# Graph attention layer: a reordered prologue with h0 turned with only its mean off, and the last half of head 0's row spread in float32r from diagonals

## The edit

- Mean only: DVE sums x with a reduction, and DVE and ACT take only the mean off (`centre`); the moments are taken later, off that path. `h0_t` is then without the factor of each token, which is put on afterwards: on the scores where DVE copies them out of PSUM, on the values by a new `v_scale` = v times factor, and on `y` in 8 ACT operations in place of one.
- Order of the prologue: `h0` is turned in pairs of tiles, each as soon as DVE or ACT has it; the score weights are made in two parts, the second last; the first 2 heads of `fp` are loaded ahead of the second half of `fc_t`; the relu of the second half of `h0_t` goes from DVE to ACT; 2 + 2 fewer warm-up products.
- Key maximum and query column: `k_diag` is gone, PE takes `k_max` broadcast against the identity; head 0's query column is made first, in one DVE operation, and the other heads' later.
- Head 0: the first tile is filled in two pieces of 256 columns, and PE begins after the first. The last half of the row is spread, ahead of tile 6 in place of tile 4, by two float32r products of 512 columns of ones with diagonals (8 ACT operations), in place of four float32 products (8 passes).

```diff
-WARM_UP = (18, 4)
+WARM_UP = (16, 2)
...
+            fc_cols, fp_cols = (buf.rearrange("p h d -> p (h d)") for buf in (fc_t, fp))
+            sp.dma_start(half(fc_cols, 0), half(fc_t_in, 0)).then_inc(fc_loaded[0], 16)
+            sp.dma_start(fp_cols[:, 0:2 * D], fp_in[:, 0:2 * D]).then_inc(fp_loaded[0], 16)
+            sp.dma_start(half(fc_cols, 1), half(fc_t_in, 1)).then_inc(fc_loaded[1], 16)
+            sp.dma_start(fp_cols[:, 2 * D:], fp_in[:, 2 * D:]).then_inc(fp_loaded[1], 16)
...
-                    pe.wait_ge(ln[0]["s_mv"], 1)
+                    pe.wait_ge(ln_shift_ready, 1)
                 pe.matmul(block(slot_b, 0), ones[:, :], ones[:, :], start=True, stop=True)
 
-            def turn_h0(part):
-                pe.wait_ge(ln[0]["s_out"], part + 1)
-                pe.wait_ge(h0_act_ready, part + 1)
-                for t in range(*LN_PARTS[0][part]):
+            def turn_h0(pair):
+                part, by_act = pair // 2, pair % 2
+                pe.wait_ge(h0_act_ready if by_act else ln[0]["s_out"], part + 1)
+                for t in (2 * pair, 2 * pair + 1):
                     last = pe.transpose(block(slot_b, t), h0[:, t, :], ident)
-                last.then_inc(h0_turned, 1)
+                if by_act:
+                    last.then_inc(h0_turned, 1)
...
-            def spread_rows(i):
-
+            def spread_first_rows():
                 pe.wait_ge(r_col_ready, 1)
-                if i == 1:
-                    pe.wait_ge(values_ready, T)
                 for t in range(T // 2):
-                    column = r_col[:, 0, i * T // 2 + t:i * T // 2 + t + 1]
-                    last = pe.matmul(block(r0_ps[i], t), column.to_broadcast([P, P]), ident, start=True, stop=True)
+                    last = pe.matmul(block(r0_ps[0], t), r_col[:, 0, t:t + 1].to_broadcast([P, P]), ident, start=True, stop=True)
                 last.then_inc(r0_product, 1)
 
+            def spread_last_rows():
+                pe.wait_ge(values_ready, T)
+                pe.wait_ge(diag_ready, 1)
+                pe.matmul(r0_ps[1], ones_r[:, :], diag_hi, start=True, stop=False)
+                pe.matmul(r0_ps[1], ones_r[:, :], diag_lo, start=False, stop=True).then_inc(r0_product, 1)
+
+            def score_weights(part):
+                pe.wait_ge(fc_loaded[part], 16)
+                for h in range(part * H // 2, (part + 1) * H // 2):
+                    last = pe.matmul(w_kq_ps[:, h, :], fc_t[:, h, :], vecs[:, 0:KQ_WIDE], start=True, stop=True)
+                last.then_inc(kq_product, 1)
+
             pe.wait_ge(vecs_loaded[0], 16)
-            for h in range(H):
-                if h % (H // 2) == 0:
-                    pe.wait_ge(fc_loaded[h // (H // 2)], 16)
-                last = pe.matmul(w_kq_ps[:, h, :], fc_t[:, h, :], vecs[:, 0:KQ_WIDE], start=True, stop=True)
-            last.then_inc(kq_product, 1)
             turn_h0(0)
+            turn_h0(1)
+            score_weights(0)
+            turn_h0(2)
+            first_value_weights()
+            turn_h0(3)
+            score_weights(1)
             score_bias()
-            first_value_weights()
-            turn_h0(1)
             pe.wait_ge(w_kq_ready, 1)
             pe.wait_ge(w_val_ready, 1)
-            pe.wait_ge(b_sum_ready, 1)
             for t in range(T):
                 if t % (T // 2) == 0:
                     pe.wait_ge(h0_t_ready[t // (T // 2)], 1)
                 scores_and_values(t)
-            other_value_weights(2, 6)
+            other_value_weights(2, 5)
             pe.wait_ge(k_part_ready, 1)
             pe.transpose(kt_ps, k_part[:, :], ident).then_inc(k_part_turned, 1)
-            other_value_weights(6, H)
-            pe.wait_ge(k_diag_ready, 1)
-            pe.matmul(km_ps, ones[0:H, :], k_diag[:, :], start=True, stop=True).then_inc(k_max_spread, 1)
+            other_value_weights(5, H)
+            pe.wait_ge(k_max_ready, 1)
+            pe.matmul(km_ps, k_max[:, :].to_broadcast([H, P]), ident[0:H, 0:H], start=True, stop=True).then_inc(k_max_spread, 1)
...
-                    pe.wait_ge(tile_filled, T * j + t + 1)
+                    if j + t == 0:
+                        pe.wait_ge(first_cols_filled, 1)
+                    else:
+                        pe.wait_ge(tile_filled, T * j + t + 1)
                     for work in side.get(t, ()):
                         work()
                     scores = ring[:, tile_slot(j, t), :]
                     for i in range(end - first):
+                        if j + t == 0 and i == 2:
+                            pe.wait_ge(tile_filled, 1)
...
+                    attend(j, {4: [turn_query_rows], 6: [spread_last_rows]} if j == 0 else {})
...
-                    last = act.activation(h0[:, t, :], x_in[:, t, :], ACT.Identity, bias=ln_shift[:, t:t + 1],
-                                          scale=ln[0]["rstd"][:, t:t + 1])
+                    last = act.activation(h0[:, t, :], x_in[:, t, :], ACT.Identity, bias=ln_shift[:, t:t + 1])
                 last.then_inc(h0_act_ready, 1)
-            act.wait_ge(kq_product, 1)
-            copy(w_kq.rearrange("p (i h) -> p h i", i=2), w_kq_ps[:, :, 0:2]).then_inc(w_kq_ready, 1)
             act.wait_ge(h0_turned, 1)
             act.activation(half(h0_t, 0), half(slot_b, 0), ACT.Relu).then_inc(h0_t_ready[0], 1)
             act.wait_ge(w_product, 1)
             copy(w_val[:, 0:2, :].rearrange("p h d -> p (h d)"), w_first_ps).then_inc(w_val_ready, 1)
+            act.wait_ge(h0_turned, 2)
+            act.activation(half(h0_t, 1), half(slot_b, 1), ACT.Relu).then_inc(h0_t_ready[1], 1)
+            act.wait_ge(kq_product, 2)
+            copy(w_kq.rearrange("p (i h) -> p h i", i=2), w_kq_ps[:, :, 0:2]).then_inc(w_kq_ready, 1)
...
-            act.wait_ge(q_ready, 1)
-            act.activation(r_col[:, :, :], r_col[:, :, :], ACT.Exp, scale=-HALF_SPAN).then_inc(r_half_ready, 1)
-            act.wait_ge(r_half_ready, 1)
-            act.activation(r_col[:, :, :], r_col[:, :, :], ACT.Square, scale=HALF_C).then_inc(r_col_ready, 1)
+            def query_columns(n, heads):
+                act.wait_ge(q_ready, n)
+                act.activation(r_col[:, heads, :], r_col[:, heads, :], ACT.Exp, scale=-HALF_SPAN).then_inc(r_half_ready, 1)
+                act.wait_ge(r_half_ready, n)
+                act.activation(r_col[:, heads, :], r_col[:, heads, :], ACT.Square, scale=HALF_C).then_inc(r_col_ready, 1)
+
+            query_columns(1, slice(0, 1))
...
+                    if h == 0 and t == 1:
+                        copy(r0_hi[:, :], r_col[:, 0, T // 2:T]).then_inc(r0_hi_ready, 1)
+                        copy(ones_r[:, :], ones[:, :])
+                    if h == 0 and t == 3:
+                        query_columns(2, slice(1, H))
                     if t == 0:
                         copy(values[h][:, :, D:W], v_col[:, :, h:h + 1])
+                        act.wait_ge(v_scale_ready, 1)
                     act.activation(values[h][:, t, 0:D], first_values(t) if h == 0 else block(slot_b, t), ACT.Copy,
-                                   scale=v_col[:, t, h:h + 1]).then_inc(values_ready, 1)
+                                   scale=v_scale[:, t, h:h + 1]).then_inc(values_ready, 1)
...
+            def diagonals():
+                for cols, buf in ((r0_hi, diag_hi), (r0_lo, diag_lo)):
+                    if buf is diag_lo:
+                        act.wait_ge(r0_split, 1)
+                    for t in range(T // 2):
+                        last = act.activation(block(buf, t), ident, ACT.Copy, scale=cols[:, t:t + 1].bitcast(F32))
+                last.then_inc(diag_ready, 1)
+
             scale_values(0)
+            diagonals()
             store_query_rows()
             scale_values(1)
+            act.wait_ge(r0_product, 2)
             copy(h0_hi, h0_t[:, :]).then_inc(h0_hi_ready, 1)
             for k in range(-1, H - 2):
                 if k >= 0:
...
                 else:
                     act.wait_ge(ln[0]["s_out"], 2)
                     act.wait_ge(h0_act_ready, 2)
-                    act.activation(y[:, :, :], h0[:, :, :], ACT.Relu).then_inc(y_ready, 1)
+                    act.wait_ge(ln[0]["s_rstd"], 2)
+                    for t in range(T):
+                        last = act.activation(y[:, t, :], h0[:, t, :], ACT.Relu, scale=ln[0]["rstd"][:, t:t + 1])
+                    last.then_inc(y_ready, 1)
...
-                if layer == 0:
-                    b = (a + b) // 2
-                    dve.scalar_tensor_tensor(out=ln_shift[:, b:b + 2], in0=s["mv"][:, b:b + 2, 0], scalar=-1.0,
-                                             in1=s["rstd"][:, b:b + 2], op0=ALU.mult, op1=ALU.mult)\
-                       .then_inc(ln_shift_ready, 1)
                 for t in range(a, b):
                     last = dve.tensor_scalar(dst[:, t, :], src[:, t, :], s["mv"][:, t, 0:1], s["rstd"][:, t:t + 1],
                                              ALU.subtract, ALU.mult)
```

(102 more changed lines are left out.)

## What the kernel has to compute

```python
# x (8, 1024, 128) float32, adj (8, 1024, 1024) of zeros and ones, 8 heads of 128
h = maximum(layernorm(x), 0)                      # (x - mean) / sqrt(var + 1e-5)
feat = (h @ fc_w + fc_b).reshape(bs, n, 8, 128).transpose(0, 2, 1, 3)
q, k = feat @ q_w + q_b, feat @ k_w + k_b
attn = softmax(leaky_relu(q + k.T + (1 - adj) * -1e9, 0.01))
x = x + sigmoid((attn @ feat).reshape(...) @ fp_w + fp_b + h)
# a second layer follows, untouched by the change: layernorm, relu, a 17 tap convolution,
# a Gaussian kernel over all pairs, a GRU cell
```

## Baseline

| | before |
|---|---|
| time, median of 3 runs | 202.02 us (202.02 to 202.05) |
| profiled execution, its time and the span of its slowest core (core 1) | 203.01 us, 201.2 us |
| span of cores 0, 2, 3, 4, 5, 6, 7 | 199.3, 200.0, 200.0, 199.9, 200.2, 200.0, 200.2 us |
| mean granted PE clock, core 1 / core 3 | 0.992 / 1.000 |
| busy on core 1: PE, DVE, ACT, POOL | 97%, 85%, 34%, 7% |
| chain that ended last: share of PE / of DMA | 92% / 4% |
| DVE, one tile of 128x1024 (row, `p_col`, `adj_t`), mean | 1042 ns |
| `adj_t` loads: 4, 1 MB each, median from issue to landing | 15.6 us |

### One profiled run, no edit

How to read it: one execution, slowest core, us unless ns; L and a number is a source line. 1 busy time by engine, 2 the same in 40 slices (tenths; PEclk the granted TensorE clock), 3 DMA queues, 4 the chain that set the end, 5 groups by cost and what they waited for, 6 DMA issues and landing times.

```text
span 201.2 us, 3894 instructions; the slowest of 8 cores (199.3 to 201.2 us)
## 1 busy us (share of the span) xinstructions
PE 195.2 (97%) x1567; PEld 188.6 (94%) x1567; DVE 170.7 (85%) x340; ACT 68.9 (34%) x151; POOL 14.8 (7%) x22
## 2 busy tenths in 40 slices
PE   8899999999999999999999999999999999999992
PEld 8898899999999999999999999999989899987892
DVE  1613989999999999999999988768879799999585
ACT  2325381310220032160040040001764895973441
POOL 0600000090000000000000023000202000000000
PEclk9969999999999999999999999999999999999999
DMA  6799419803030300300300000000111011000003
GB/s 166 206 315 334 171 18 237 337 7 104 0 107 0 80 28 0 107 0 10 98 2 0 3 0 0 3 0 0 23 25 20 9 20 18 0 0 0 0 0 104
DMA packets 8160, 12.85 MB, mean 64 GB/s; under 512 B 5008, under 2 KB 5840, under 8 KB 7504
## 3 DMA queue, kind: packets, MB, share of 16 engines
q1 hardware_dynamic: 7920, 12.32, 21.5%
q10 hardware_dynamic: 224, 0.30, 0.4%
HBM read 11.53 MB, written 0.56 MB: 60 GB/s over the span
## 4 chain that ended last, share of the span: by engine, by line
PE 92%; DMA 4%; ACT 2%; DVE 1%; SPq 1%; issue 0%
PE banks L544 57%; PE banks L592 9%; PE banks L644 5%; PE banks L662 4%; DMA fc_t<-in_fc_t 4%; PE banks L706 2%; PE banks L633 2%; PE banks L466 1%; PE banks L465 1%; PE banks L467 1%; PE banks L446 1%; PE banks L569 1%; PE banks L562 1%; PE banks L426 1%; ACT values L751 1%; PE banks L484 1%
## 5 line engine op out<-in xcount | busy, mean ns | idle before, releaser
L544 PE MATMUL banks<-values,ring 128*128 128x129 f32 x1024 | 116.0, 275 | 0.3 <-ACT values L751 0.3
L544 PEld LDWEIGHTS banks<-values,ring 128*128 128x128 f32 x1024 | 115.2, 192 | 0.5 <-issue 0.5
L1004 DVE SCALAR_TENSOR_TENSOR ring<-r_row,p_col,adj_t 128x1024 f32<-128x1024 f32 (+2 forms) x72 | 70.7, 1042 | 4.4 <-PE banks L544 4.3
L763 ACT ACTIVATE values<-banks,v_col 128x128 f32<-128x128 f32 x48 | 13.0, 382 | 31.2 <-PE banks L467 31.2
L1025 DVE SCALAR_TENSOR_TENSOR y<-banks,rden,y 128x128 f32<-128x128 f32 x64 | 17.6, 344 | 0.4
L712 ACT ACTIVATE values<-v_col 128x8 f32<-128x8 f32 x8 | 1.4, 212 | 34.0 <-PE banks L467 33.4
L1004 DVE SCALAR_TENSOR_TENSOR ring<-banks,p_col,adj_t 128x512 f32<-128x512 f32 x16 | 10.8, 744 | 2.5 <-ACT v_col L742 1.8
L1125 DVE TENSOR_TENSOR ring<-ring,adj_t 128x1024 f32<-128x1024 f32 x8 | 9.8, 1221 | 0.5 <-ACT ring L880 0.5
L712 ACT ACTIVATE kern_hi_tiles<-ring 128x1024 fp32r<-128x1024 f32 x8 | 8.5, 1058 | 4.3 <-DVE ring L1125 4.2
L1134 DVE TENSOR_TENSOR kern_lo_tiles<-ring,kern_hi_tiles 128x1024 fp32r<-128x1024 f32 x8 | 9.8, 1221 | 0.0
L592 PE MATMUL banks<-conv_hi 128*128 128x256 f32 (+1 forms) x34 | 8.4, 284 | 0.0
(11 more groups left out here) (215 smaller groups left out, 274.2 us busy)
## 6 DMA issues: line engine op xcount, KB each, us to landing
adj_t<-in_adj_t SPq DMA_DIRECT2D x4, 1024.0 KB, 15.6
r_row<-r_rows SPq DMA_DIRECT2D x7, 512.0 KB, 4.2
layer<-in_raw SPq DMA_DIRECT2D x1, 1472.0 KB, 11.2
fc_t<-in_fc_t SPq DMA_DIRECT2D x2, 256.0 KB, 5.9
fp<-in_fp SPq DMA_DIRECT2D x1, 512.0 KB, 8.2
out_t<-ring SPq DMA_DIRECT2D x4, 128.0 KB, 1.8
late<-in_late SPq DMA_DIRECT2D x1, 368.0 KB, 11.6
ring<-x_blocks SPq DMA_DIRECT2D x16, 20.0 KB, 1.9
```

The lines of the kernel that those rows point to most:

```text
L544: last = pe.matmul(o_block(j, i), block(scores, first + i), values[h % 4][:, t, :], start=(t == 0 and i % 3 == 0), stop=(t == T - 1), skip ...
L763: act.activation(values[h % 4][:, t, 0:D], slot_b[:, (2 * i + h % 2) * D:(2 * i + h % 2 + 1) * D], ACT.Copy, scale=v_col[:, t, h:h + 1]).t ...
L1004: dve.scalar_tensor_tensor(out=ring[:, tile_slot(j, t), cols], in0=rows, scalar=p_col[:, t, h:h + 1], in1=adj_t[:, t, cols], op0=ALU.max, ...
```

## A guess before measuring

The prediction took a chain of short steps to bound the time until 20 us, then PE. Gains of 2.7 us, partly taken back by adj_t's DMA-bound arrival and DVE's slack, came to about 2 us: 200.1 us, range 199.3 to 201.3.

## Measured

The edit hardly moved the run time (-0.33%).

| | before | changed |
|---|---|---|
| time, median (range) | 202.05 us (201.73 to 202.28) | 201.32 us (200.71 to 202.41), 20 executions |
| ratio, 95% interval | | 0.9967 (0.9959 to 0.9976) |
| profiled execution: time, slowest span | 203.01, 201.2 us | 202.41, 200.6 us |
| profiled execution: median span of the 8 cores | 200.0 us | 198.6 us |
| repeated executions: median over them of the median core's span | 199.72 us (18, run beside the first four experiments) | 198.58 us (20) |

The kernel became faster by 0.7 us, a third of the 2.0 us forecast. The ratios of the experiments stand against the kernel before on the same chip (202.02 us for the first four, 202.08 us for the last two, medians).

The account below looks back on a forecast made before the run.

Parts of the forecast that it names:

- Head 0 begins near 17.8 us instead of 19.89: Prologue: the shortened chain of DVE, POOL, ACT and PE steps lets head 0 start near 17.8 us instead of 19.89.
- moments off the path: Prologue: without POOL's power on the path and with h0's second half turned earlier, score products begin at 10.8, not 12.15: 1.3 us.
- the key maximum: Prologue: dropping the key maximum's diagonal (0.22 and hand-over) and shortening the query column give 0.5 us more.
- the split first tile: Head 0's first tile, split so that PE can begin sooner: 0.3 us.
- adj_t comes no earlier; tile 6 starts at 24.5, 2.4 us won there: Job 0, tile 6: DMA-bound piece, filled at 24.0, spread until 24.5; PE starts then instead of 26.9, winning 2.4 us.
- The spread is 0.6 us cheaper on PE: Head 0's last half row: its spread on PE falls from 1.16 to about 0.5 us, 0.6 us more.
- DVE's slack of 1.8 us at the first pair is used up: First pair of values: DVE's weight split ends near 33.3, when PE arrives too, so the 1.8 us slack is gone.
- The gain stays to the end, and the extra ACT work is free: After the first pair: DVE's tiles outrun PE's, so the gain lasts; some 3 us of extra ACT work lies in idle time.
- The sum, 2 us from a 200.0 us core: Whole kernel: gains less what adj_t and DVE's slack take back, about 2 us, giving 200.1 us.
- The other side, a clock that falls while PE waits for loads: PE idle for fc_t or adj_t: granted clock falls, span 1.2 us longer, gain cut to 0.5 us: 202.7 us; slower overall 0.06.

Follow-up runs that it names:

- the first four experiments: Changed kernel with 10 + 2 warm-up products (202.02 us); with job 0's adj_t columns first (undisturbed 200.62, 200.45 us); with the float32 spread (201.13 us); with the first two together (200.46 us).
- the last two: adj_t's columns of job 0 loaded ahead of job 1's: in the changed kernel 200.71 us (ratio 0.9927), in the kernel before 202.12 us (0.9991).

## Afterwards

### Why the prediction was right in its mechanism and wrong in its size

The change made the kernel faster by 0.7 us (0.9967, interval 0.9959 to 0.9976), where 2.0 us were forecast. The main cause of that outcome: the reordered prologue starts head 0 1.6 us earlier on the median core (18.19 from 19.80 us), and the load of the adjacency matrix, adj_t, which comes no earlier, then becomes the bound. With adj_t loaded so that head 0's first half comes first, the changed kernel took 200.71 us (0.9927, 0.9904 to 0.995); the same edit to the kernel before gave 202.12 us (0.9991, 0.9974 to 1.0008). So adj_t took 0.6 us of the changed kernel's gain and nothing of the old one's time. In the spans of the cores it is 0.35 us on the slowest and 0.4 us on the median core; the rest of the 0.6 us lies in the part of the time outside the spans, for which no cause is shown. With adj_t out of the way the gain was 1.4 us. The other 0.6 us of the 2.0 are steps that came out smaller than forecast, told below; no run parts them from each other.

- **Head 0 begins near 17.8 us instead of 19.89, from moments off the path (1.3), the key maximum (0.5) and the split first tile (0.3): right on the core that was read, too large for eight.** That core measured 17.92; the cores' median went from 19.80 to 18.19, the undisturbed ones to between 17.61 and 18.49. The forecast saw the load of fc_t (the weights of the scores) as the last bound of the prologue. On the seven cores whose clock held it was PE's own order: warm-up, turning of h0 and weights follow one another, the turning began between 7.1 and 8.0 us, on six of them the later, the later the core's clock rose (5.9 to 7.1 us), and on one when x had landed and DVE was through with it, and head 0 came 10.5 us behind it on all. Where the turning began earlier or fc_t landed later, fc_t was the bound, as the forecast had it: head 0 then began 8.44 us behind its second half, which was so on the two slowest cores with the new order of adj_t's loads. With six warm-up products fewer head 0 began at 17.4 us in the median, but the time was 202.02 us (ratio 1.0002, 0.9986 to 1.0017): adj_t held five of the profiled cores, and in 7 of 10 executions the clock fell on some core. The three executions without that took 201.22 to 201.85 us.
- **adj_t comes no earlier; tile 6 starts at 24.5, 2.4 us won there: the bound was named, its size was not, and this is the step that failed.** It took one core's landing, 23.22 us, and 1.3 us from there to PE. On that core the piece now landed at 23.51 and PE began tile 6 at 24.93, 1.4 us later, where before it had got there at 26.78: 1.85 us won, not 2.4, and 1.7 at the pair of values. DVE's split of the weights was to end at 33.3 and ended at 33.80, from 33.85, as DVE could begin job 1 only behind the spread, at 25.13 in place of 24.7. And one core's landing does not stand for eight: across the cores of all traces with the old order of adj_t's loads it lay between 22.3 and 24.7 us, and in the traces with the diagonals the pair follows 10.43 us later on every core that it holds. The kernel's time is that of the slowest of eight, so a late landing or a late start on one core is enough to set it. Before, slack behind the landing (0.45 to 2.0 us by the same measure) hid those differences; the slowest span of repeated executions lay at 200.0 to 200.5 us, in the changed kernel at 198.7 to 199.9 us (19 executions, all but the one with the fallen clock).
- **The spread is 0.6 us cheaper on PE: mis-sized.** From the first pass to the next tile's first product it was 0.99 us, not 1.16, and with two passes of 512 columns it is 0.54 to 0.56: 0.43 us won. The split first tile costs 0.16 us in job 0's first four tiles (3.90 from 3.74 us, as PE waits for tile 1), and 0.15 us is lost as PE reaches the pair with DVE's split not yet done, which leaves 0.12 us from head 0's start to the pair (15.62 against 15.74). With the float32 spread back in the changed kernel the time was 201.13 us (0.9954, 0.9938 to 0.9971), no worse.
- **DVE's slack of 1.8 us at the first pair is used up: right.** The split of the weights now ends 0.14 to 0.15 us ahead of the pair on every core.
- **The gain stays to the end, and the extra ACT work is free: right** to about 0.2 us: from job 2's first product to the end the cores took 163.0 us before and 163.2 us after in the median (162.9 and 163.2 on the core that was read). What the ACT work costs was not measured apart.
- **The sum, 2 us from a 200.0 us core: taken from one profiled execution.** In repeated executions the median core of before took 199.72 us and that of the changed kernel 198.58, 1.14 us less; the slowest core 200.2 and 199.2, 1.0 us less; the time 0.7 us less.
- **The other side, a clock that falls while PE waits for loads:** it is there, on one core of the profiled execution (span 200.6 us, half clock from 11.9 to 15.3 us, behind fc_t's latest landing of the eight, 10.31 us), but in 1 of 20 executions only. In the kernel before the same core had run at half clock from 11.0 to 14.4 us; the 0.72 to 0.75 given for it ahead are means over longer windows.

Open: between the slowest span and the time lie 1.74 to 1.98 us in 36 executions of the kernel before, median 1.8, and 1.81 to 2.44 us, median 2.19, in the 20 of the changed one; with the new order of loads 1.79 to 1.91, but also 1.76 to 1.85 in three executions of the changed kernel with the float32 spread, and up to 2.39 with the shorter warm-up. That is 0.3 to 0.4 us of the difference between the spans' gain and the time's, it lies outside what the traces hold, and no run shows whether the change or the series of executions makes it. Why a core's clock reaches the full level early or late is open too.

### What to carry to other kernels

When a prologue gets shorter, list what else arrives at a fixed time, and work out for each of them the earliest time of the next join: here max(start + 15.62, adj_t + 10.43), and for the start in turn max(turning + 10.5, fc_t + 8.44). A load that had half a microsecond of slack is the new bound of a gain of two. Read the landing on all cores, for the slowest one sets the time, and load first what the first job reads: half of each row was enough here, and was worth nearly as much again in time as the change (0.6 us to 0.7). That figure leaves out two of the ten executions with the new order, in which one core's clock was 0.983 and its span 4 us longer.

### What the runs showed that was not expected

- By the traces' clock records, cores reached the full PE clock between 3.8 and 7.2 us after their first instruction, with a warm-up that began at 0.98 us in each; within one execution of the changed kernel at 4.18 on core 2 and 7.14 on core 0. Until then a pass took 0.21 us instead of 0.11, and the clock column still said 1.00. Work that stands behind a fixed number of warm-up products inherits a part of that spread: head 0 began at 17.61 to 18.49 us.
- Fewer warm-up products started the work earlier and made the time 0.7 us longer: on one core gaps of PE ahead of loads (busy 4.8 of 6 us, no wait for a load over 0.8 us) were followed by half clock from 11.9 to 15.3 us, 2 us on that core's span. The clock fell like this, ahead of 16 us, on five profiled cores of the changed kernel and its variants. On each of them the second half of fc_t had landed at 10.2 us or later or x at 6.2 us or later, and on none of the others; no run moved these loads, so it is shown as a coincidence and not as the cause.
